# A fused attention and gated feed-forward block: statistics order, x loads and rotary waits changed

**Profiler page.** One profiled execution on the slowest core, in us unless ns is written; L12 is line 12 of the kernel. 1 busy time (PEld: TensorE's weight loads), 2 busy tenths in 40 slices (PEclk: granted clock), 3 DMA queues, 4 the chain that ended last, 5 costly groups with the idle time before them and its releaser, 6 DMA issues.

```text
span 2456.7 us, 37472 instructions; the slowest of 8 cores (2435.1 to 2456.7 us)
## 1 busy us (share of the span) xinstructions
PE 2043.8 (83%) x13456; PEld 876.0 (36%) x13456; DVE 1533.3 (62%) x2826; ACT 1223.3 (50%) x1453; POOL 722.4 (29%) x932
## 2 busy tenths in 40 slices
PE   2627798988979798898989889897989889798957
PEld 0213343433434343343433334343433334343323
DVE  1424666666766676676667667666676667666454
ACT  2321654727454572746535273654726364562733
POOL 1423215151331515033151503215151422415021
PEclk9758999999989999999989999999999999999978
DMA  9894555465556556555656665555566655565331
GB/s 231 282 309 144 148 164 146 142 165 147 148 156 179 151 145 189 130 147 157 165 146 159 184 144 149 139 163 148 142 183 157 160 153 149 156 157 150 97 93 60
DMA packets 302753, 388.95 MB, mean 158 GB/s; under 512 B 215792, under 2 KB 215920, under 8 KB 298992
## 3 DMA queue, kind: packets, MB, share of 16 engines
q1 hardware_dynamic: 285296, 323.64, 49.1%
q10 hardware_dynamic: 17280, 62.92, 8.5%
HBM read 292.11 MB, written 44.04 MB: 137 GB/s over the span
## 4 chain that ended last, share of the span: by engine, by line
PE 57%; POOL 11%; DVE 9%; DMA 9%; ACT 8%; issue 4%; SPq 2%; DVEq 0%; POOLq 0%; ACTq 0%
PE pj L587 10%; PE pj L610 9%; PE pj L563 9%; PE av L542 6%; PE pj L631 5%; POOL yb L1163 5%; PE sA L496 5%; PE sB L524 3%; PE sA L524 3%; ACT P L975 3%; ACT oa L1031 3%; DVE P L778 3%; PE sB L496 2%; DMA xs<-x 2%; PE sA L462 2%
## 5 line engine op out<-in xcount | busy, mean ns | idle before, releaser
L975 ACT ACTIVATE P<-sB,small 128x1024 bf16<-128x1024 f32 (+1 forms) x304 | 324.9, 1069 | 156.2 <-PE sB L524 155.5
L975 ACT ACTIVATE P<-sA,small 128x1024 bf16<-128x1024 f32 (+2 forms) x304 | 311.5, 1025 | 127.8 <-PE sA L524 121.8
L1131 POOL TENSOR_SCALAR small<-small 128x1 f32<-128x1 f32 x128 | 36.5, 285 | 1090.7 <-DVE small L728 1090.7
L496 PE MATMUL sA<-hfm,ring 128*128 128x512 bf16 x960 | 243.4, 412 | 86.5 <-DVE P L778 86.5
L563 PE MATMUL pj<-xk,ring 128*128 128x512 bf16 x1024 | 256.2, 392 | 67.3 <-DVE xk L853 67.3
L587 PE MATMUL pj<-ring,xr 128*128 128x512 bf16 x1024 | 265.8, 393 | 47.7 <-DVE xr L853 47.7
L496 PE MATMUL sB<-hfm,ring 128*128 128x512 bf16 x960 | 234.9, 401 | 41.5 <-DVE P L778 41.5
L542 PE MATMUL av<-vx,P 128*128 128x65 bf16 x4480 | 187.5, 197 | 76.5 <-DVE P L804 76.1
L610 PE MATMUL pj<-res,kact 128*128 128x512 bf16 x1024 | 249.5, 379 | 0.0
L1002 ACT ACTIVATE yb<-yb,small 128x1024 f32<-128x1024 f32 x64 | 76.0, 1234 | 338.8 <-POOL small L1145 338.8
L1031 ACT ACTIVATE oa<-h2T,small 128x512 f32<-128x512 bf16 x256 | 175.9, 719 | 131.8 <-DMA h2T<-ht 107.7
(11 more groups left out here) (81 smaller groups left out, 2941.2 us busy)
## 6 DMA issues: line engine op xcount, KB each, us to landing
xs<-x SPq DMA_DIRECT2D x126, 512.0 KB, 4.3
ring<-wk_bf SPq DMA_DIRECT2D x64, 512.0 KB, 5.1
ring<-wr_bf SPq DMA_DIRECT2D x64, 512.0 KB, 5.3
out<-yb SPq DMA_DIRECT2D x64, 512.0 KB, 6.5
ring<-wk_bf ACTq DMA_DIRECT2D x60, 512.0 KB, 6.1
ring<-wv_bf SPq DMA_DIRECT2D x30, 512.0 KB, 6.6
ring<-wq_bf SPq DMA_DIRECT2D x30, 512.0 KB, 7.1
ring<-wq_bf ACTq DMA_DIRECT2D x30, 512.0 KB, 6.2
```

What stands on the lines that cost most here:

```text
L496: m = e.matmul(sS[wi][:, BS * half:BS * (half + 1)], t[:, o:o + 128], hfm[:, BS * ci:BS * (ci + 1)], start=ci == 0, stop=ci == 7)
L975: e.activation(out=view(buf, BS * s + qlo, [[2560, 2], [1, BS - qlo]]), in_=view(sS[i % 2], qlo, [[BS, 2], [1, BS - qlo]]), func=AF.Exp, s ...
```

**Starting point.**

| | before |
|---|---|
| time, median of 3 runs | 2462.53 us (2453.68 to 2467.48) |
| profiled execution: time, span | 2458.24 us, 2456.7 us |
| PE busy | 2043.8 us, 83% |
| DVE busy | 1533.3 us, 62% |
| ACT busy | 1223.3 us, 50% |
| POOL busy | 722.4 us, 29% |
| chain that ended last, by engine | PE 57%, POOL 11%, DVE 9%, DMA 9%, ACT 8%, issue 4% |

**Reference program.**

```python
def reference(x, Wq, bq, Wk, bk, Wv, bv, Wo, bo, Wr, Wk2, Wv2, mu_r, mu_k):   # x: 32 x 2048 x 1024
    h = layernorm(x)
    q, k, v = rope(h @ Wq.T + bq), rope(h @ Wk.T + bk), h @ Wv.T + bv          # 16 heads of 64
    a = banded_attention(q, k, v, window=512)      # blocks of 512 rows, keys of this block and the one before
    x = x + layernorm(a @ Wo.T + bo)
    h = layernorm(x)
    prev = shift_one_row(h)
    xr, xk = mu_r * h + (1 - mu_r) * prev, mu_k * h + (1 - mu_k) * prev
    f = sigmoid(xr @ Wr) * (square(relu(xk @ Wk2)) @ Wv2)
    return x + layernorm(f)
```

**Change tried.**

- The epsilon of each norm is added by DVE right behind its statistics, one instruction a tile; it was added by POOL ahead of the reciprocal root (one instruction for a pair of tiles in norms w and y).
- The statistics of the y norm's last tile come ahead of the rotary products of the second key part, where they came behind them.
- The third and fourth x tiles to be added go into the gate buffers oa and are loaded as soon as the previous block's last results have left these; they went into xs, after the first and second addition had freed it. The stores of those results and the rotary tables of p = 2 change places in the SP queue accordingly, and the store of the second tile comes earlier.
- Each half of a query or key product waits for the rotary products of its own half of the part before; both waited for all four.

```diff
@@ load_x
+            if residual and j >= 2:
+                dm = e.dma_start(out=oa[sl][:, :], in_=src)
+                if b > 0:
+                    dm._wait_ge(v_out, n_t(b - 1, j))
+                else:
+                    dm._wait_ge(v_hx, n_t(0, j))
+                dm.then_inc(d_x0[sl], 16)
+                return
             dm = e.dma_start(out=xs[sl][:, :], in_=src)
             if residual:
-                if j >= 2:
-                    dm._wait_ge(g_y, n_t(b, j - 2))
-                elif has(b + 1):
+                if has(b + 1):
                     dm._wait_ge(v_hx, n_t(b + 1, j + 2))
...
@@ program_sync
+                if fin and r == 7:
+                    put_out(it - 1, 1)
                 load_weights(e, at(it, "r%d" % r))
             if att:
                 put_ao(it, 7)
+            for tj in (2, 3):
+                if fin:
+                    put_out(it - 1, tj)
+                if att:
+                    load_x(it, tj, True)
             load_cs(it + 1, 2)
-            if fin:
-                for tj in range(1, 4):
-                    put_out(it - 1, tj)
-            if att:
-                load_x(it, 2, True)
-                load_x(it, 3, True)
             load_cs(it + 1, 3)
@@ qk_group
             if half == 0:
                 need(n, it, p)
-                if p > 0:
-                    e.wait_ge(v_rope, n_rope(it, p - 1, wi, 1, 1))
-                else:
-                    e.wait_ge(a_v, n_8(it, 1 + 2 * wi))
+            if p > 0:
+                e.wait_ge(v_rope, n_rope(it, p - 1, wi, half, 1))
+            else:
+                e.wait_ge(a_v, n_8(it, half + 2 * wi))
@@ stats
             e.bn_aggr(mv[:, :], stt[:, :])._wait_ge(v_st[k], n_t(b, j)).then_inc(v_mv[k], 1)
+            e.tensor_scalar(mv[:, 1:2], mv[:, 1:2], 4 * EPS if k == "f" else EPS, None, ALU.add)._wait_ge(
+                v_mv[k], n_t(b, j)).then_inc(v_ve[k], 1)
@@ program_vector
             if att:
                 stats_y(it, 2)
+                stats_y(it, 3)
             rope(it + 1, 1, 1)
-            if att:
-                stats_y(it, 3)
@@ rstd
-            e.tensor_scalar(mv[:, 1:2], mv[:, 1:2], eps, None, ALU.add)._wait_ge(v_mv[k], n_t(b, j)).then_inc(g_ve[k], 1)
-            e.tensor_tensor(rs[:, :], mv[:, 1:2], mhalf, ALU.pow)._wait_ge(g_ve[k], n_t(b, j)).then_inc(g_rs[k], 1)
+            e.tensor_tensor(rs[:, :], mv[:, 1:2], mhalf, ALU.pow)._wait_ge(v_ve[k], n_t(b, j)).then_inc(g_rs[k], 1)
@@ rstd_pair
-            e.tensor_scalar(var, var, EPS, None, ALU.add)._wait_ge(v_mv[k], n_t(b, 2 * i + 1)).then_inc(g_ve[k], 1)
-            e.tensor_tensor(rs, var, mhalf2, ALU.pow)._wait_ge(g_ve[k], n).then_inc(g_rs[k], 1)
+            e.tensor_tensor(rs, var, mhalf2, ALU.pow)._wait_ge(v_ve[k], n_t(b, 2 * i + 1)).then_inc(g_rs[k], 1)
@@ add_x
-            e.wait_ge(d_x[tj % 2], n_x(it, tj, True))
-            e.tensor_tensor(y[tj], y[tj], xs[tj % 2][:, :], ALU.add)._wait_ge(a_on, n_t(it, tj)).then_inc(g_y, 1)
+            if tj < 2:
+                e.wait_ge(d_x[tj], n_x(it, tj, True))
+            else:
+                e.wait_ge(d_x0[tj % 2], 16 * (it + 2))
+            src = xs[tj] if tj < 2 else oa[tj % 2]
+            e.tensor_tensor(y[tj], y[tj], src[:, :], ALU.add)._wait_ge(a_on, n_t(it, tj)).then_inc(g_y, 1)
```

More of the change, by code:

```diff
@@ L117, in build_core @@
     v_mv = {k: sem("v_mv_" + k) for k in "xwyf"}
+    v_ve = {k: sem("v_ve_" + k) for k in "xwyf"}
     a_cast, a_v, a_exp, a_tanh, a_rel = sem("a_cast"), sem("a_v"), sem("a_exp"), sem("a_tanh"), sem("a_rel")
     a_on, a_hy, a_fn, a_u = sem("a_on"), sem("a_hy"), sem("a_fn"), sem("a_u")
-    g_ve = {k: sem("g_ve_" + k) for k in "xwyf"}
     g_rs = {k: sem("g_rs_" + k) for k in "xwyf"}
@@ L172, in n_x @@
         if residual:
-            before = 1 + 4 * b + (2 if b + 1 < NIT else 0)
+            before = 1 + 3 * b + (2 if b + 1 < NIT else 0)
         else:
-            before = 0 if b == 0 else 1 + 4 * (b - 1)
-        return 16 * (before + j // 2 + 1)
+            before = (0 if b == 0 else 1 + 3 * (b - 1)) + j // 2
+        return 16 * (before + 1)
     def n_two(b, j):
@@ L312, in load_x @@
                 return
+            if residual and j >= 2:
[6 more added lines that the diff above has]
+                return
             dm = e.dma_start(out=xs[sl][:, :], in_=src)
             if residual:
-                if j >= 2:
-                    dm._wait_ge(g_y, n_t(b, j - 2))
-                elif has(b + 1):
+                if has(b + 1):
                     dm._wait_ge(v_hx, n_t(b + 1, j + 2))
                 else:
-                    dm._wait_ge(g_y, n_t(b - 1, j + 2))
+                    dm._wait_ge(g_y, n_t(b - 1, j))
             elif j >= 2:
@@ L325, in load_x @@
             elif b > 1:
-                dm._wait_ge(g_y, n_t(b - 2, j + 2))
+                dm._wait_ge(g_y, n_t(b - 2, j))
             dm.then_inc(d_x[sl], 16)
@@ L1127, in cast_late, with rstd @@
             e.tensor_copy(late_place(j), LSTAGE[j % 3])._wait_ge(d_lat[j % 3], 16 * (j // 3 + 1)).then_inc(g_cast, 1)
-        def rstd(k, b, j, eps):
+        def rstd(k, b, j):
             stt, mv, rs, nm = lns[k, j]
-            e.tensor_scalar(mv[:, 1:2], mv[:, 1:2], eps, None, ALU.add)._wait_ge(v_mv[k], n_t(b, j)).then_inc(g_ve[k], 1)
-            e.tensor_tensor(rs[:, :], mv[:, 1:2], mhalf, ALU.pow)._wait_ge(g_ve[k], n_t(b, j)).then_inc(g_rs[k], 1)
+            e.tensor_tensor(rs[:, :], mv[:, 1:2], mhalf, ALU.pow)._wait_ge(v_ve[k], n_t(b, j)).then_inc(g_rs[k], 1)
             if k != "x":
@@ L1174, in program_gpsimd @@
         for j in range(4):
-            rstd("x", 0, j, EPS)
+            rstd("x", 0, j)
         for p in range(4):
@@ L1183, in program_gpsimd @@
                 if nxt and 2 <= r <= 5:
-                    rstd("x", it + 1, r - 2, EPS)
+                    rstd("x", it + 1, r - 2)
                 if fin and r == 3:
@@ L1190, in program_gpsimd @@
                 if fin and r > 4:
-                    rstd("f", b, r - 5, 4 * EPS)
+                    rstd("f", b, r - 5)
             if fin:
-                rstd("f", b, 3, 4 * EPS)
+                rstd("f", b, 3)
             rope_sum(it + 1, 0, 0)
```

**After the run.** Change in run time: -2.7%.

The changed kernel takes 2396.74 us (median of 4 runs, 2392.27 to 2400.64) where the kernel before took 2461.13 us in the runs beside it: a ratio of 0.9731, 95% interval 0.9704 to 0.9758, 64 us. The profiled execution took 2400.64 us with a span of 2398.2 us on its slowest core.

What follows compares the result with a forecast made beforehand. PE was taken to be held by waits for rotary products on DVE, behind POOL's sums. Waits (67 us) and shorter gaps (10 to 15 us), less 6 us for DVE additions, gave some 75 us off: 2387 us, between 2345 and 2430.

Steps and rivals of the forecast that it cites:

- Half waits let PE start 1.5 us earlier at three places, up to 4.5 us a block: Query and key products: PE starts two rotary products, 2 x 0.745 us, earlier at three waits a block, up to 4.5 us.
- The moved statistic takes out most of POOL's 3.63 us: Y norm: most of POOL's 3.63 us wait ahead of a reciprocal root goes, which feeds a 4.09 us wait of PE.
- the third wait of PE: PE's third wait for rotary products in a block, 4.09 us long, said to be fed by POOL's 3.63 us wait.
- Early x loads under 1 us a block: Additions of x on POOL: early loads are worth the 9.9 us that POOL waited for x, under 1 us a block.
- The additions on DVE cost 0.4 us a block, 6 us: Sixteen small epsilon additions a block on DVE, each estimated at 0.21 us, charged 0.4 us a block, 6 us.
- 67 us of waits gone: PE's waits for rotary products ahead of sA and sB: 4.5 us of 8.5 us a block gone, 67 us.
- 10 to 15 us from shorter gaps: Matmuls behind PE's waits are slow, sA's mean 412 ns against sB's 401 ns; shorter gaps give 10 to 15 us.

**Why the prediction was right, and where its reasons were not.**

The change put epsilon on DVE, the fourth y statistic ahead of the second key part's rotary products, two x loads into idle buffers, and let each half product wait for its own half's rotary products. The prediction was 2387 us against 2396.7 us measured, 74 us off against 64 us. Its place (PE's waits for rotary products in the second stage) was right; the split among the parts was not.

**The main cause.** Before the change, DVE and POOL waited for each other between the block's last bias addition and the last rotary product of the third key part: DVE was busy 20.7 of 28.6 us and stood idle 7.9 us a block, 6.4 us of it until POOL's rotary sums had freed a buffer, while POOL stood with these sums behind norm steps that waited for DVE's statistics. After the change DVE is busy 21.4 of 22.5 us and idle 1.1 us, and the second stage went from 61.5 to 54.6 us a block. Three parts did this. Each put back alone brings idle time of DVE back and costs time: the fourth statistic behind the rotary products again 4.8 us of idle time a block and 29 us of the kernel's time, epsilon on POOL 3.7 us and 31 us (interval about 17 to 45), the old x loads 2.0 us and 18 us. They overlap, since their sum of 78 us is over the whole gain of 64 us. In the changed kernel POOL's sums are no longer the limit: with half of them left out in three parts of four the second stage stayed at 55.0 us and the kernel took 2400.6 us. That DVE's own work is the limit there now is read from its being 95% busy; no run tested it.

**"Half waits let PE start 1.5 us earlier at three places, up to 4.5 us a block."** This step failed. With the half waits taken out the kernel took 2400.4 us beside 2400.6 us for the changed kernel (ratios 0.9737 and 0.9731); with the half waits alone the kernel before got 11 us faster, where 4.5 us a block would be 67. PE began sooner at one place and waited longer at the next, as the rotary products that it waited for stand on DVE behind the y statistics (in one stage they started 0.1 us behind the last of these), and DVE does not wait for PE there. The wait moved on to the next place: without half waits PE waited 35.6 us ahead of sA and 27.3 us ahead of sB, with them 26.1 and 34.8 us.

**"The moved statistic takes out most of POOL's 3.63 us."** Right, in the timeline the wait is gone, and the 29 us that it costs to put the statistic back are the most certain of the parts. The prediction used it only to feed the third wait of PE and gave it no term of its own; with the statistic put back PE's waits for rotary products ahead of all sA products rose from 26.1 to 65.7 us, and the first scaling came 1.0 us a block later.

**"Early x loads under 1 us a block."** Low: 18 us for the part with its stores, 1.2 us a block. With the old loads put back POOL waited 15.2 us for x, in the middle of the chain, and the second stage was 1.3 us a block longer. The bias additions' wait for stores, 17.1 us before and none after, can't be credited: with the new order of stores it was 14.2 to 18.0 us in three variants.

**"The additions on DVE cost 0.4 us a block, 6 us."** Wrong in sign. The instruction takes 154 ns, not 210 ns, and the 229 ns step that it takes off POOL stood three times in the chain to the last addition of x. With epsilon back on POOL, DVE waited 35.7 us for those additions instead of 4.6 us. The estimate compared durations on two engines; what counted was which engine the chain waits for. The Trainium skill, "VectorE: DVE Perf Modes", section "The TRN2 errata — SBUF-src ops pay a fixed extra latency per instruction", says that the measured fixed term of a single DVE operation is about 150 cycles; at the 0.96 GHz that the page gives this is an estimate of 156 ns. The trace agrees, with 154 ns for one element a partition. The Trainium skill, "GPSIMD Engine Reference", section "Elementwise — side-by-side cycle accounting", names two software dispatch hops for an instruction on GpSimd where DVE has one, without a time for them; the traces show 229 to 285 ns for this step there, and do not show what it is made of.

**"67 us of waits gone."** The sum of the waits did fall by 67 us (128.0 to 60.9 us), but by the statistic, epsilon and the x loads and not by the half waits; that it is the very sum that was forecast is luck.

**"10 to 15 us from shorter gaps."** Mis-sized, and read from the wrong column: the 412 and 401 ns are durations of matmuls that overlap, so their difference is not PE's time (by busy time sA cost 8.5 us more than sB, 243.4 against 234.9). By busy time sA's matmuls went from 253 to 227 ns each, 25 us over 960, and sB's stayed at 245 ns. In one stretch of 7 us the granted clock was 0.59 of full speed, mostly at the lower of its levels of 1.2 and 2.4 GHz, behind a 4.09 us wait of PE; it was 1.00 where the wait was gone.

**Not foreseen: 42 us given back.** Of the 104 us by which the second stages got shorter, 67 us are these waits and about 25 us the faster sA products; the kernel gained 64 us. PE's products ended 6.9 us earlier a block, but the transposes into h2T only let the first scaling start 2.8 us earlier (58.3 to 55.5 us after the stage began): it fell from 3.2 us ahead of the next scores to 0.9 us behind them, and the attention stage grew from 81.6 to 84.6 us. Part of it is a buffer: the y norm's results of tiles three and four go into the two ht buffers of tiles one and two, and now wait for the first transposes: the scaling of tile three started 2.1 us a block after POOL's last step for it, where it was 0.04 us before the change. With two of the four transposes left out the attention stage was 81.9 us again, and the kernel took 2373.3 us. With the first scalings put behind two exps on ACT, a weight load went out beside the third and fourth transposes, these took a median of 11.3 and 11.1 us instead of 7.0 and 6.6 us, the scalings started 4.8 us a block later, and the kernel took 2422.7 us with the second stage unchanged. The prediction's total came near by luck: it had the second stage's gain about 25 us too small, some 80 us of waits and faster products against 104 us, charged 6 us for the additions on DVE that in truth gained, and missed this loss of 42 us.

Open stays how much of the 27 us from leaving out two transposes is their own time, how much the wait for the ht buffers and how much the traffic, and why the scaling comes late in some blocks and not in others of the changed kernel. Also open are the 12 us of the second stages' gain that are neither the waits nor the sA products.

**What to carry to other kernels.**

Before a shorter wait is booked as a gain, follow what its release feeds: on engines that run in order, ask what stands behind it in the queue and what that one waits for. Add up the idle time of each engine in the stretch where the matmul engine waits: 7.9 us a block of DVE's, with POOL named as what ended it, pointed at the parts that paid and away from the half waits. Price small steps by the engine that the chain waits for, not by their length: taking 0.23 us steps off POOL was worth about 31 us, though DVE got 0.15 us a tile in exchange. And when one of two paths into the next stage is made shorter, look up how far ahead the other one is; here it was 3.2 us, and a gain of 6.9 us ran past it.

**What the runs showed of the hardware that was not expected.**

The same addition of epsilon to one column took 154 ns on DVE (128x1) and 229 ns (128x2) to 285 ns (128x1) on POOL. A transpose of 128x1024 bf16 into h2T took a median of 6.2 us from issue to landing before and 6.5 us after, with a longest of 7.8 and 12.0 us, where the transposes into hfm took a median of 3.1 us in both kernels. When one more weight load was issued within 3 us of the third transpose, the third and fourth took a median of 11.3 and 11.1 us instead of 7.0 and 6.6 us. Halving the columns of POOL's sums from 512 to 256 in three parts of four brought their mean from 1275 to 863 ns, that is about 725 ns for the shorter ones if the whole ones kept 1275 ns.
